# Where the turned maxima are added to the rows of q in a 16-head attention on one core

## The diff under test

The turned maxima go to a use of `later`, into one of the two pairs of banks that VectorE empties, at the same slot as before. The product of the identity with the rows of q is dropped, and with it the copy by ScalarE out of its bank; VectorE adds the rows of q to the turned maxima and writes the sum. Waits are moved to match.

```diff
--- before.py
+++ after.py
@@ -163,7 +163,7 @@
             at(soon, 4 + i + i // 2, "all", 0, i)
             at(soon, 98 + 3 * i, "all", 1, i)
         for u in range(len(UNITS)):
-            at(soon, PER * (u + 1) + 1, "shift", u)
+            at(later, PER * (u + 1) + 1, "shift", u)
             at(later, PER * (u + 1) + LEAD + 5, "z", u)
         for i in range(2):
             at(soon, -2, "x", 0, i)
@@ -243,7 +243,7 @@
                 b, g, half = UNITS[u]
                 kt, hh = divmod(r, GH)
                 out = open_soon(("s", t))
-                pe.wait_ge(a_act, sturn["shift", u] + 1)
+                pe.wait_ge(a_dve, lturn["shift", u] + 1)
                 mm(out, alone[u // 2 % 2][:, hh, kt * P:(kt + 1) * P], shifted[u % 2][:, :], start=True, stop=True).then_inc(a_soon, 1)
 
             pe.wait_ge(ld_ident, 16)
@@ -304,18 +304,6 @@
                             done = mm(out[:, a * P:(a + 1) * P], xT[b][:, j * P:(j + 1) * P], w0[:, 2, :], start=True,
                                       stop=True)
                         done.then_inc(a_soon, 1)
-                    elif kind == "shift":
-                        u = use[1]
-                        G, half = divmod(u, HALVES)
-                        out = open_soon(use)
-                        pe.wait_ge(a_identr, 1)
-                        rows_ready(pe, G, 3 + half)
-                        mm(out, identr[:, :], qrows[G % 3][:, half * BANK:(half + 1) * BANK], start=True, stop=False)
-                        pe.wait_ge(a_neg, u + 1)
-                        for q in range(QT):
-                            done = mm(out[:, q * P:(q + 1) * P], nmax[u % 2][:, q, :, :].rearrange("p h c -> p (h c)"),
-                                      identr[:, :], start=False, stop=(q == QT - 1))
-                        done.then_inc(a_soon, 1)
                     elif kind == "zT":
                         b, i = use[1:]
                         out = open_soon(use)
@@ -324,7 +312,16 @@
                             done = tr(out[:, a * P:(a + 1) * P], xin[:, b * TPB + 4 * i + a, :], ident[:, :])
                         done.then_inc(a_soon, 1)
                 for use in later.get(slot, ()):
-                    if use[0] == "z":
+                    if use[0] == "shift":
+                        u = use[1]
+                        out = open_later(use)[0]
+                        pe.wait_ge(a_identr, 1)
+                        pe.wait_ge(a_neg, u + 1)
+                        for q in range(QT):
+                            done = mm(out[:, q * P:(q + 1) * P], nmax[u % 2][:, q, :, :].rearrange("p h c -> p (h c)"),
+                                      identr[:, :], start=True, stop=True)
+                        done.then_inc(a_later, 1)
+                    elif use[0] == "z":
                         out = open_later(use)[0]
                         pe.wait_ge(a_oT, use[1] + 1)
                         for q in range(QT):
@@ -389,8 +386,6 @@
                         b, i = use[1:]
                         dst = vaug[b][:, 4 * i:4 * i + 4, :, 0:DH0].rearrange("p k h d -> p (k h) d")
                         act.copy(dst, out.rearrange("p (k d) -> p k d", d=DH0)).then_inc(a_act, 1)
-                    elif kind == "shift":
-                        act.copy(shifted[use[1] % 2][:, :], out).then_inc(a_act, 1)
                     elif kind == "zT":
                         act.copy(zT[use[2]][:, :], out).then_inc(a_act, 1)
                 u, r = divmod(slot - LEAD - PVLAG - 1, PER)
@@ -427,12 +422,20 @@
                         if r == PER - 1:
                             dv.wait_ge(a_dve, k + 1)
                             if u >= 2:
-                                dv.wait_ge(a_soon, sturn["shift", u - 2] + 1)
+                                dv.wait_ge(a_later, lturn["shift", u - 2] + 1)
                             hi, lo = (nmax[u % 2][:, :, :, c] for c in (QK_ROWS, QK_ROWS + 1))
                             vec.tensor_scalar(hi, mx[u % 2][:, :, :], -1.0, None, ALU.mult).then_inc(v_own, dv.up())
                             dv.wait_ge(v_own, dv.steps)
                             vec.scalar_tensor_tensor(lo, mx[u % 2][:, :, :], -1.0, hi.bitcast(F32), ALU.mult,
                                                      ALU.subtract).then_inc(a_neg, 1)
+                    elif use[0] == "shift":
+                        u = use[1]
+                        G, half = divmod(u, HALVES)
+                        rows_ready(dv, G, 3 + half)
+                        if u >= 2:
+                            dv.wait_ge(a_soon, sturn["s", 2 * PER * (u - 1) - 1] + 1)
+                        vec.tensor_tensor(shifted[u % 2][:, :], qrows[G % 3][:, half * BANK:(half + 1) * BANK].bitcast(F32),
+                                          out, ALU.add).then_inc(a_dve, 1)
                     elif use[0] == "z":
                         b, g, half = UNITS[use[1]]
                         if use[1]:
@@ -529,7 +532,7 @@
                 else:
                     sp.wait_ge(p_lo, 4 * b + 4)
                     if G >= 3:
-                        sp.wait_ge(a_soon, sturn["shift", HALVES * (G - 3) + HALVES - 1] + 1)
+                        sp.wait_ge(a_dve, lturn["shift", HALVES * (G - 3) + HALVES - 1] + 1)
                 parts = (all_hi, all_lo, all_hi) if j else (all_hi, all_hi, all_lo)
                 for hh in range(GH):
                     src = slice((g * GH + hh) * DH0, (g * GH + hh + 1) * DH0)
```

## The computation

```python
x = layernorm(x + L0_attn(x));  x = layernorm(x + L0_ffn(x))       # a_ tiles; b_ tiles
x = layernorm(x + L1_attn(x));  x = layernorm(x + L1_ffn(x))       # c_ tiles; d_ tiles

def L0_attn(x, mask, Wq, Wk, Wv, Wout):
    n, s, d = x.shape                                              # 2, 1024, 128
    q = (x @ Wq).reshape(n, s, 16, 8); k = ...; v = ...
    attn = jnp.einsum('nqhd,nkhd->nqkh', q, k) / np.sqrt(8)
    attn = jax.nn.softmax(attn, axis=-2)                           # over the keys
    z = jnp.einsum('nqkh,nkhd->nqhd', attn, v).reshape(n, s, d)
    return x + z @ Wout
```

## Where the time went without the edit

| what | value |
|---|---|
| time, median of 3 runs | 1256.51 us (1252.0 to 1257.13) |
| the profiled execution: its own time | 1251.21 us |
| its span in the profile | 1249.3 us |
| TensorE matmul (PE) busy | 1124.0 us, 90% of the span |
| VectorE (DVE) busy | 831.5 us, 67% |
| ScalarE (ACT) busy | 801.9 us, 64% |
| chain of work that ended last | PE 66%, DVE 18%, ACT 8%, issue 5% |
| first attention: 42 to 67 us | PE 24.46, DVE 20.83, ACT 17.59 us busy of 25 |
| first attention: 118 to 144 us | PE 25.57, DVE 19.00, ACT 17.70 us busy of 26 |

### One profiled run, no edit

The page is one execution under the profiler, slowest core; times in us unless marked ns, Lnnn a source line. Parts: engine busy times, 40 slices in busy tenths (PEclk is TensorE's granted clock), DMA queues, the critical chain, the costliest instruction groups (busy, mean ns, idle before and its releaser), DMA issues.

```text
span 1249.3 us, 22255 instructions
## 1 busy us (share of the span) xinstructions
PE 1124.0 (90%) x8200; PEld 768.9 (62%) x8232; DVE 831.5 (67%) x1900; ACT 801.9 (64%) x1809; POOL 386.2 (31%) x373
## 2 busy tenths in 40 slices
PE   6899999999999986888888888887788999999997
PEld 3455555555555533566666666666566788888996
DVE  4877767778777716787788877777677446445232
ACT  3566676666666674688888988887344555544442
POOL 3030000000000006877777787776232001001000
PEclk8999999999999998999999999999899999999999
DMA  3341002010100001101111112110310000000000
GB/s 81 78 134 26 13 1 36 4 26 1 27 13 1 1 1 34 31 20 32 28 24 33 23 29 57 32 24 16 96 35 10 1 1 1 10 1 10 1 9 10
DMA packets 35229, 31.51 MB, mean 25 GB/s; under 512 B 16164, under 2 KB 27728, under 8 KB 34736
## 3 DMA queue, kind: packets, MB, share of 16 engines
q1 hardware_dynamic: 34688, 29.88, 10.5%
q10 hardware_dynamic: 432, 0.20, 0.1%
HBM read 12.89 MB, written 1.05 MB: 11 GB/s over the span
## 4 chain that ended last, share of the span: by engine, by line
PE 66%; DVE 18%; ACT 8%; issue 5%; POOL 2%; DMA 0%; SPq 0%; POOLq 0%; ACTq 0%; DVEq 0%
PE psum L238 10%; PE psum L263 10%; PE psum L1263 8%; PE psum L247 8%; ACT b_p L834 4%; PE psum L769 3%; DVE a_mx L424 3%; PE psum L722 3%; PE psum L1252 2%; DVE b_t L898 2%; PE psum L675 2%; PE psum L753 2%; PE psum L1254 2%; PE psum L1253 2%; PE psum L1282 2%
## 5 line engine op out<-in xcount | busy, mean ns | idle before, releaser
L424 DVE TENSOR_REDUCE a_mx<-psum 128x1 f32<-128x1024 f32 x256 | 304.0, 1221 | 94.4 <-PE psum L263 93.7
L361 ACT ACTIVATE a_p<-psum 128x512 f32<-128x512 f32 x512 | 268.8, 603 | 132.1 <-PE psum L247 132.0
L263 PE MATMUL psum<-a_alone,a_q 128*128 128x512 f32 x512 | 218.1, 432 | 12.7 <-DVE a_mx L424 7.4
L247 PE MATMUL psum<-a_shifted,a_alone 128*128 128x512 f32 x512 | 200.5, 397 | 1.8 <-ACT a_p L361 1.8
L263 PEld LDWEIGHTS psum<-a_alone,a_q 128*128 128x128 f32 x512 | 95.9, 190 | 139.0 <-DVE a_mx L424 88.5
L1424 ACT ACTIVATE d_h<-psum 128x512 f32<-128x512 f32 x128 | 75.9, 598 | 110.3 <-PE psum L1254 105.7
L834 ACT ACTIVATE b_p<-psum,b_mx,b_ss 128x128 f32<-128x128 f32 x256 | 113.8, 455 | 43.4 <-DVE b_mx L967 42.6
L238 PE MATMUL psum<-a_p,a_v 128*9 128x512 f32 x1024 | 133.8, 595 | 4.5 <-ACT a_oT L401 4.5
L1263 PE MATMUL psum<-d_pj,d_h 128*128 128x128 f32 x1024 | 119.6, 277 | 0.8 <-ACT d_h L1424 0.8
L1263 PEld LDWEIGHTS psum<-d_pj,d_h 128*128 128x128 f32 x1024 | 118.0, 194 | 1.9 <-issue 1.2
L247 PEld LDWEIGHTS psum<-a_shifted,a_alone 128*128 128x128 f32 x512 | 95.6, 188 | 29.3 <-ACT a_p L361 14.2
(11 more groups left out here) (198 smaller groups left out, 2212.7 us busy)
## 6 DMA issues: line engine op xcount, KB each, us to landing
b_va<-b_v SPq DMA_DIRECT2D x60, 128.0 KB, 2.3
b_rot<-in_c_rot SPq DMA_DIRECT2D x2, 1024.0 KB, 6.4
d_fc_in<-in_fc_w SPq DMA_DIRECT2D x8, 256.0 KB, 2.7
d_pj<-in_proj_w SPq DMA_DIRECT2D x8, 256.0 KB, 5.2
a_q<-a_hi SPq DMA_DIRECT2D x56, 32.0 KB
a_alone<-a_hi SPq DMA_DIRECT2D x56, 32.0 KB
b_wqkv<-in_wqkv SPq DMA_DIRECT2D x2, 768.0 KB
x<-in_x SPq DMA_DIRECT2D x4, 256.0 KB, 3.5
```

Source lines behind the costliest of these rows:

```text
L247: mm(out, alone[u // 2 % 2][:, hh, kt * P:(kt + 1) * P], shifted[u % 2][:, :], start=True, stop=True).then_inc(a_soon, 1)
L263: done = mm(out[i], qrows[G % 3][:, q0:q0 + P], alone[G % 2][:, hh, i * BANK:(i + 1) * BANK], start=True, stop=True)
L361: act.activation(probs[t % PROBS][:, :], out, ACTF.Exp, scale=1.0 / float(DH0) ** 0.5).then_inc(a_act, 1)
L424: vec.reduce_max(mx[u % 2][:, qt, hh:hh + 1], psum[:, 2 * (k % 2):2 * (k % 2) + 2, :].rearrange("p a k -> p (a k)"), AXX).then_inc(a_dve, 1)
```

## A guess before measuring

TensorE, issuing without a gap in the attention stage, was taken to set the time by its order of work. The terms 14 x 0.61 + 0.69 - 0.2 = 9.0 us gave 1265.5 us, within 1259 to 1271.

## On the chip

New time over old: 1.0079, so slower.

The changed kernel took 1264.75 us (median of 6 runs, 1258.21 to 1270.4) against 1254.83 us for the kernel before (6 runs, 1252.0 to 1257.81). The ratio is 1.0079 with a 95% interval of 1.0043 to 1.0115: slower, by 9.9 us between the medians, and between some 5 and 14 us by the interval.

A forecast was written before the change was run, and what follows sets the result against it.

The forecast's parts named there:

- The cause: After each turn, the next slot's products wait for the maximum of the slot just before, starting about 0.6 us later.
- 14 turns at 0.61 us: At every turn but the first and last, TensorE starts the next slot 0.61 us later, dropped product's saving included.
- No later gap to win it back: In the attention stage, TensorE finds no later gap to recover the roughly 0.6 us lost behind a turn.
- the sum hidden: VectorE's new sum takes about 0.69 us, ends ahead of the score two slots on, and adds no time.
- The first turn: 0.69 us: At the first turn no scores run and VectorE takes maxima back to back, so the sum's 0.69 us is added whole.
- The last turn: 0.2 us won: The last turn has no maxima behind it, so it wins about 0.2 us.
- The sum of the terms: Over the whole kernel, 14 x 0.61 + 0.69 - 0.2 = 9.0 us added.
- The opposite case: The next slot's products do not stall after turns; only 16 x 0.23 = 3.7 us is saved, giving 1252.8 us.

## Afterwards

### Why the prediction was right, and which of its terms were off

A slot is TensorE's work on 128 queries of one head, from which VectorE takes one maximum; a turn is the place, once in 16 slots, where the maxima of a unit are transposed. There are 16 turns, counted here from 0.

**The cause.** The prediction said that the turned maxima, in VectorE's rotation of two pairs of banks, make TensorE wait for the maximum of the slot just before. That is the main cause of the measured loss of 9.9 us (1264.75 against 1254.83 us, ratio 1.0079, 1.0043 to 1.0115). An empty place put behind each turn of the old kernel, with no new sum, gave 1265.15 us, ratio 1.009 (1.0068 to 1.0113); VectorE's sum with the turned maxima left in ScalarE's bank gave 1251.67 us, ratio 0.9986 (0.996 to 1.0012). Both stand against 1252.78 us, the old kernel beside them.

**14 turns at 0.61 us.** At each turn but the first and the last, the next slot was to start 0.61 us later, the dropped product already taken off. It started 2.28 us after the slot before where it had been 1.65 us, so 0.63 us later; and as its first weights are loaded after the wait and no longer beside other products, the score behind it came 0.34 us after it (262.67 to 263.01) where the old trace has the rows 0.28 us apart (254.29 to 254.57). The distance of two turns grew from 25.99 to 26.67 us, some 0.67 us per turn. The products of the turned maxima started 2.35 us later than before at turn 1 (counted from 0; 67.49 against 65.14 us) and 12.13 us later at turn 15 (453.18 against 441.05 us): the 14 turns between cost 12.13 - 2.35 = 9.8 us, where the prediction had 8.5 us. This is the main term that was sized too low: the weight load behind the wait was left out of it, and one turn cost more (next point).

**One turn was late for another reason as well.** At turn 2 the maxima are negated by two small operations of VectorE while GpSimd works on its tables. Timeline of the kernel before, then of the changed one:

```profile
87.80 4.87 POOL L478 TENSOR_TENSOR b_rot<-b_rot,b_scales 128x256 f32<-128x256 f32 x7
...
89.11 0.84 DVE L432 TENSOR_SCALAR a_nmax<-a_mx 128x16 fp32r<-128x16 f32 x1
...
89.98 0.67 DVE L434 SCALAR_TENSOR_TENSOR a_nmax<-a_mx,a_nmax 128x16 fp32r<-128x16 f32 x1
...
91.84 0.50 PE L263 MATMUL psum<-a_alone,a_q 128*128 128x512 f32 x1 [0.16 <-DVE a_mx L424]
```

```profile
92.35 0.81 DVE L427 TENSOR_SCALAR a_nmax<-a_mx 128x16 fp32r<-128x16 f32 x1
...
93.20 0.67 DVE L429 SCALAR_TENSOR_TENSOR a_nmax<-a_mx,a_nmax 128x16 fp32r<-128x16 f32 x1
...
95.05 0.66 PE L321 MATMUL psum<-a_identr,a_nmax 128*128 128x128 f32 x4 [0.74 <-DVE a_mx L419]
...
96.18 0.49 PE L263 MATMUL psum<-a_alone,a_q 128*128 128x512 f32 x1 [0.47 <-DVE a_mx L419]
```

The two took 0.84 and 0.67 us before, 0.81 and 0.67 us after, where they take 0.18 and 0.19 us at other turns. In the old kernel the maximum behind them ended in time for all but 0.16 us. In the changed one TensorE waited twice: 0.74 us before the turn (its pair of banks was that of two places back, whose maximum came late) and 0.47 us behind it. The distances from turn 1 to turn 2 and from there to turn 3 grew by 1.58 and 0.17 us, 1.75 together, where twice 0.67 us are 1.34: 0.4 us more. The size depends on the execution: with the empty place the two operations took 1.96 and 0.19 us at this turn, and with the sum cut to 64 columns 2.19 and 0.19 us. The Trainium skill, page "SBUF — State Buffer", section "Who interferes with whom", says that a VectorE instruction with two inputs in SBUF, or in a mode that uses both ports, shuts out a GpSimd instruction that reads SBUF and is shut out by it; the trace agrees with that, with 0.67 us for the one with two inputs where 0.19 us is usual.

**No later gap to win it back, the sum hidden.** The prediction said that TensorE finds no later gap for the lost time, and that VectorE's sum ends ahead of the first score that needs it. Both held. From turn 3 on the distance from turn to turn grew by 0.67 to 0.70 us each time but one (0.57 us), up to turn 14. With the sum cut to 64 columns (0.21 us in place of 0.68 us) the kernel still took 1263.45 us, ratio 1.0071 (1.0044 to 1.0097), and its wait at the turn was 0.69 us, the same. The sum itself was forecast at 0.69 us and measured at 0.68 us.

**The first turn: 0.69 us.** No scores run yet there and VectorE takes one maximum after the other, so the sum was to be added whole. This step is not what the changed kernel shows. The turn cost 1.33 us: 2.35 us at turn 1, less 1.02 us that the changed kernel's execution was already late when its first maxima were complete (41.57 against 40.55 us), before anything was different (granted clock 0.78 against 0.88 between 24 and 30 us). Timeline of the changed kernel at its first turn, its windows (stretch, busy us of PE, PEld, DVE, ACT, POOL, PEclk, DMA share, GB/s), and VectorE at the same turn with the sum cut to 64 columns:

```profile
41.89 2.35 DVE L419 TENSOR_REDUCE a_mx<-psum 128x1 f32<-128x1024 f32 x2
...
43.16 1.12 PE L321 MATMUL psum<-a_identr,a_nmax 128*128 128x128 f32 x4 [0.35 <-DVE a_mx L419]
...
44.29 1.65 PE L263 MATMUL psum<-a_alone,a_q 128*128 128x512 f32 x3
44.32 0.69 DVE L437 TENSOR_TENSOR a_shifted<-a_q,psum 128x512 fp32r<-128x512 f32 x1
...
45.55 5.92 DVE L419 TENSOR_REDUCE a_mx<-psum 128x1 f32<-128x1024 f32 x5 [0.55 <-PE psum L263]
```

```profile
36.00:42.00 6.00, 5.41 (x11) 2.27 (x10) 5.80 (x8) 0.00 (x0) 0.00 (x0) 0.57 0.35 49
42.00:50.00 8.00, 7.64 (x23) 4.91 (x23) 7.32 (x7) 3.26 (x6) 0.00 (x0) 0.68 0.36 51
```

```profile
42.46 2.35 DVE L420 TENSOR_REDUCE a_mx<-psum 128x1 f32<-128x1024 f32 x2
44.88 0.22 DVE L438 TENSOR_TENSOR a_shifted<-a_q,psum 128x64 fp32r<-128x64 f32 x1
46.12 6.05 DVE L420 TENSOR_REDUCE a_mx<-psum 128x1 f32<-128x1024 f32 x5 [1.02 <-PE psum L263]
```

VectorE takes the sum at 44.32, but then idles 0.55 us until the next maximum at 45.55, because TensorE's products come late. From the end of the maxima ahead of the sum (41.89 + 2.35 = 44.24) to that start it is 1.31 us. With the sum of 64 columns it is 1.31 us too (44.81 to 46.12), 1.02 us of it idle, and with the empty place, where VectorE only copies for 0.16 us, again 1.31 us (44.06 to 45.37), 1.16 us of it idle. So in these traces the length of the sum did not set the time here; TensorE's products did. TensorE had waited 0.35 us for a maximum ahead of the turn, and its granted clock was 0.57 and 0.68 in these stretches, so for a part at the 1.2 GHz level, where the kernel before had 1.00. How much of the 1.33 us the low clock made and how much the order of work, no run takes apart. With the turned maxima in ScalarE's bank, where TensorE came earlier, the next maximum did follow the sum without a gap (sum from 42.97, maximum from 43.56), as forecast. The low clock began ahead of the turn, at 36 to 42 us, in the traces of all three kernels with the place. In the kernel with the sum but without the place it began behind 42 us (0.79 between 42 and 50 us), and in the old kernel it did not occur here. What the kernels do up to there is the same, or nearly so, and one trace of each cannot tell whether that is chance.

**The last turn: 0.2 us won.** There the dropped product was to be saved and nothing waits behind it. The changed kernel was 12.13 us later than the old one at the last turn and 11.88 us later at ScalarE's last copy of the products with v (478.02 against 466.14 us): 0.25 us won.

**The sum of the terms.** 9.8 + 1.3 - 0.25 is 10.9 us in the two profiled executions, against 9.0 us forecast and 9.9 us between the medians. The spans differ by 12.9 us; 1.0 us of it stands ahead of the first turn and 1.0 us behind the stage, where the work is the same. That the forecast of 1265.5 us came within 1 us of the measured 1264.75 us is in part luck: it started from 1256.51 us, the median of three runs, where the six runs have 1254.83 us, and this offsets the 0.9 us by which the loss was forecast too small. The opposite case named beside the forecast, that nothing stalls and only the product's 3.7 us are saved, did not come about; the kernel where the turned maxima stayed in ScalarE's bank, in which nothing stalls at the turn, gained 1.1 us between the medians, and its interval holds no gain as well.

### What to carry to other kernels

Before a use is put into a rotation of banks, count which earlier use it and its follower will wait for: with two buffers, one more place turns "two slots back" into "the slot just before", and the price is what is left of that slot's reader at that moment, here 0.67 us at every turn with the 0.24 us of the dropped product already taken off. What TensorE does between the two uses can cover it. The old kernel shows that in its own timeline, where the output of a unit takes a place in the same rotation (line 331), but ahead of a block of products with v:

```profile
264.87 1.22 DVE L424 TENSOR_REDUCE a_mx<-psum 128x1 f32<-128x1024 f32 x1
...
265.00 0.66 PE L331 MATMUL psum<-ident,a_oT 128*128 128x128 f32 x4 [0.16 <-DVE a_mx L424]
...
265.59 1.04 PE L238 MATMUL psum<-a_p,a_v 128*9 128x512 f32 x8
...
266.57 0.50 PE L263 MATMUL psum<-a_alone,a_q 128*128 128x512 f32 x1
```

The maximum of the slot just before ends at 266.09, while TensorE works on the block, and the next slot starts at 266.57 with no wait. Behind the turned maxima stood no such block, and moving them ahead of one was not tried.

Work moved to an engine with slack can be nearly free while the buffer that moves with it is not (ratio 0.9986 for the sum alone, 1.009 for the place alone), so the two are weighed apart.

### What the runs showed of the hardware beyond the forecast

- A wait in TensorE costs a little more than its length: the first weights behind it are loaded when it ends and not beside another product. Two products with their weights follow each other in 0.23 us in the running stream and in 0.34 us behind a wait (262.67 to 263.01). It is 0.34 us behind the blocks with v as well (260.39 to 260.73).
- Two VectorE operations on 128x16 elements, which take 0.18 and 0.19 us at the other turns, took 0.81 to 0.84 and 0.67 us in three of the traces, and 1.96 to 2.19 and 0.19 us in the other two, while GpSimd's products of tables ran.
- TensorE's granted clock was 0.57 between 36 and 42 us in the changed kernel and 1.00 in the same stretch of the kernel before. Ahead of that TensorE did the same in both: two products of a slot, then 0.40 us of waiting for a maximum. What made the clock fall was not found.
